# Five small edits to a graph-attention layer on one Trainium2 core: GpSimd shares the normalisation, a missing head is no longer computed, TensorE is fed in a gap, the last store is split

## The chip, the cores and the metric

The kernel runs on one core of one Trainium2 chip, as one program with one launch. The metric is device time in microseconds (us). The engines are named as in the profile: PE is TensorE's matmul, PEld its weight load, DVE is VectorE, ACT is ScalarE, POOL is GpSimd, SP is SyncE, which here only issues transfers.

## The reference, cut to what matters

One layer of graph attention with a layer norm ahead of it, for 8192 nodes, 256 features and 4 heads of 64. `adj` is an 8192x8192 int32 mask (256 MB), and reading it is most of what the kernel moves.

```python
h = maximum(layernorm(x), 0)                  # 8192 x 256
hW = (h @ W).reshape(n, 4, 64)
e_src = einsum('nhd,hd->nh', hW, att[:, :64]);  e_dst = einsum('nhd,hd->nh', hW, att[:, 64:])
scores = leaky_relu(e_src[:, None, :] + e_dst[None, :, :], 0.2)
alpha = softmax(where(adj > 0, scores, -inf), axis=1)
out = x + einsum('ijh,jhd->ihd', alpha, hW).reshape(n, 256)
```

Softmax of a leaky ReLU of a sum splits into two products of exponentials, one for positive sums and one for negative. So the kernel needs no 8192x8192 scores: for each head it makes two 0/1 masks (sum positive and edge present; sum negative and edge present) and multiplies them with two sets of weighted rows, the denominator being one more column.

## The kernel before, in words

All order is written out by hand: each engine has its own instruction list, and semaphores join them. There are three stages.

**Projection (to about 125 us).** Rows are taken 128 at a time, 64 such row blocks r, in 32 pairs t. ACT normalises a row block (`normalise`, L452, Relu with scale and bias, into one of two halves of `hn`), PE transposes it (`transpose_row`, L908), DVE copies it from PSUM (`copy_hT`, L652), PE projects it (`project`, L921) and ACT stores the result (`store_h`, L458). Beside it the first 26 tiles of `adj` are read, turned to bytes by DVE (`convert`, L638), transposed by PE (`transpose_adj`, L901) and stored by ACT (`store_T`, L463). ACT's order within pair t is normalise(2t+2), store_h(2t), normalise(2t+3), store_h(2t+1), a small copy (L479), store_T of the tile before. PE's order is transpose_row(2t+1), project row 2t, transpose_adj, transpose_row(2t+2), project row 2t+1. Normalising block r waits until block r-2 has been transposed out of the same half of `hn`.

**Packing (125 to 198 us).** One maximum over the partitions is made by POOL (`partition_all_reduce`, L373); from it DVE and ACT make the exponentials and POOL scales a part of the table `coef` by 2^-12 (L376). Then ACT, PE, DVE and POOL write weighted rows in 32 x 4 portions, SP stores them to DRAM (`pack`).

**Main loop (198 to 2073 us).** 8 row groups x 4 heads, numbered g, and 4 blocks of 8 steps in each (128 blocks, 1024 steps). Per step ACT and DVE compare (L532, L776), DVE makes the two masks (L791, L799), PE runs 16 matmuls with each (L976), so 32 per step. SP loads the weights of a block into four slots (`refill`, L336; the first ones L303) and the coming tiles of `adj` (L259, a transposing transfer at L326). At the first block of head g, ACT copies the sums of head g-1 out of PSUM (`sums_out`, L556) and DVE finishes head g-1 in six steps (`epilogue`, L838 to L860): join, scale, add, reciprocal, multiply, add to x in `osb`. POOL loads x for each head (`load_x`, L405) and stores the result (`store_out`, L409). At g = 0 there is no head before: the kernel computes an epilogue on a buffer that POOL filled with ones (L396, L414), and throws it away. POOL loads the x of the second head only after that epilogue (L418). The last head's epilogue runs after all matmuls, and POOL stores it by two DMAs of 128 KB.

Of the kernel before, what the change touches and what calls it, by code (L numbers as in the profile page):

```python
# [17 lines left out]
def gat_kernel(nc: bass.Bass, x: bass.AP, adj: bass.AP, W: bass.AP, att: bass.AP, out: bass.AP):  # L18
# [55 lines left out]
    with ctx:  # L74
# [3 lines left out]
        def sem(name):  # L78
            return ctx.enter_context(nc.semaphore(name))
# [85 lines left out]
        hn_rdy = sem("hn_rdy")  # L165
# [30 lines left out]
        fin, pseq, x_ok = sem("fin"), sem("pseq"), [sem("x_ok0"), sem("x_ok1")]  # L196
        x_in, o_st, gate = sem("x_in"), sem("o_st"), sem("gate")
# [50 lines left out]
        def _(sp):  # L248
# [99 lines left out]
            blocks(sp, body)  # L348
            for s in range(NS):
                sp.wait_ge(w_slot[s], 16 * (NI * H * NB + 1))  # L350
# [7 lines left out]
        def _(pool):  # L358
# [4 lines left out]
            pool.memset(coef[:, 0, :, :], 1.0).then_inc(const_rdy, 1)  # L363

            for a, b in ((912, 1168), (1936, 2048)):
# [27 lines left out]

            pool.wait_ge(meta_cp, 3 * H * NCH)
            pool.wait_ge(x32_rdy, H * NCH)
            pool.memset(accs[:, :, :], 1.0).then_inc(out_rdy, 6)  # L396
# [17 lines left out]
            pool.memset(osb[:, 1, :, :], 0.0).then_inc(x_ok[1], 1)  # L414
# [17 lines left out]
            for g in range(NI * H - 2, NI * H):  # L432
                pool.wait_ge(fin, g + 2)
                store_out(g, g % 2)
            pool.wait_ge(o_st, NI * H * 32)
# [3 lines left out]
        def _(act):  # L439
# [7 lines left out]
            def normalise(r):  # L447

                if r % QR == 0:
                    act.wait_ge(rstd_rdy, r // QR + 1)  # L450
                act.wait_ge(hT_ps, r + 1)
                act.activation(hn[:, r % 2, :], hsb[:, r, :], ACT.Relu, bias=nmr[:, r:r + 1],  # L452
                               scale=rstd[:, r:r + 1]).then_inc(hn_rdy, 1)
# [12 lines left out]
            for r in range(2):  # L466
                normalise(r)
            for t in range(NT):
                if t == QR // 2 - 2:
                    act.wait_ge(nmax_rdy, 1)  # L470
                    act.activation(wnorm, wn2, ACT.Sqrt, scale=float(C)).then_inc(nsq_rdy, 1)
                if t % (QR // 2) == 6 and t < NT - QR // 2:
                    deviations(t // (QR // 2) + 1)
                for b in range(2):
                    if t < NT - 1:
                        normalise(2 * t + 2 + b)
                    store_h(2 * t + b)
                bank = 2 + 2 * (t % 2)
                act.activation(sd[:, :, 2 * t:2 * t + 2], acc[:, bank:bank + 2, C:WE].rearrange("p b k -> p k b"),  # L479
                               ACT.Copy).then_inc(sd_rdy, 1)  # L480
                if t - 1 in TILE_AT:
                    store_T(TILE_AT.index(t - 1))
# [15 lines left out]
            for buf in range(2):  # L498
# [3 lines left out]
                           scale=HUGE).then_inc(bias_rdy, 1)  # L502
            act.wait_ge(gg_rdy, 1)
# [70 lines left out]
        def _(dve):  # L574
# [73 lines left out]
            def copy_hT(r, b):  # L648

                dve.wait_ge(hT_ps, r + 3)  # L650
                dve.wait_ge(h_ps, r + 1)
                dve.tensor_copy(hnT[:, b, :], acc[:, b, 0:C]).then_inc(hT_rdy, 1)  # L652
# [76 lines left out]
            dve.wait_ge(const_rdy, 7)  # L729
# [37 lines left out]
            def body(ib):  # L767
                def at_body(odd, g, tb, first, prep=True):
# [36 lines left out]
                    for q in range(BT // 2):  # L805
                        plus_mask(2 * q)
                        if first and q == 3:
                            epilogue(g, odd, 2)
                        plus_mask(2 * q + 1)
                        if first and q == 3:  # L810
                            epilogue(g, odd, 3)
                        minus_mask(2 * q)
                        if first and q == 3:
# [4 lines left out]
                        if first and q == 2:  # L818
# [3 lines left out]
                        if first and q == 2:  # L822
                            epilogue(g, odd, 1)
                        if first and q == 3:
                            epilogue(g, odd, 5)
# [41 lines left out]
            blocks(dve, body)  # L867
            for step in range(6):
                epilogue(NI * H, 0, step)
# [3 lines left out]
        def _(pe):  # L873
# [10 lines left out]
            pe.sem_inc(num_rdy, 1)  # L884
# [5 lines left out]
            pe.wait_ge(const_rdy, 7)  # L890
# [13 lines left out]
            def transpose_row(r, b):  # L904
                pe.wait_ge(hn_rdy, r + 1)
# [48 lines left out]
            pe.wait_ge(lom_rdy, H * NCH + 2)  # L954

# [54 lines left out]
```

## Time and profile before

| | us |
|---|---|
| three runs | 2083.11, 2083.5 (median), 2085.01 |
| the profiled execution | 2085.22 |
| its span, first to last instruction | 2083.3 |
| PE busy | 2009.6 |
| PEld busy | 1962.8 |
| ACT busy | 1944.0 |
| DVE busy | 1864.6 |
| POOL busy | 222.9 |

Busy times are sums of recorded instructions; they overlap within an engine where it pipelines. In a timeline row the columns are start, duration (for a merged row the whole stretch), engine, line, operation, written and read tiles with shapes and, in brackets, how long the engine stood idle before it and what ended that. Tile names are those of the memory: the scratch for `hn` lies in `plus`, `hsb` in `adjT`, the packed rows in `wslot`, `minus` and `raw`, the weighted tables in `accs`.

### The profile page before, as it was taken

To read this page: it belongs to the slowest core of one execution; us is meant where nothing else is said; L and a number is where in the kernel's file an instruction comes from. 1 tells how busy PE (TensorE), PEld (TensorE's weight loads), DVE (VectorE), ACT (ScalarE), POOL (GpSimd) and SP (SyncE) were. 2 spreads that over 40 slices of the span, in tenths; PEclk is the share of its full clock that TensorE was granted. 3 is DMA by queue.
4 is the path that set the end of the run, shared out by engine and by line. 5 is a ranking of instruction groups with operands and counts; after the bars stand their busy time and mean duration, and the time that the engine had idled before them with its cause. 6 is when DMAs were issued, how large, how long until landed. Compare 5 with 4: busy or idle time off the path is not lost.

```text
span 2083.3 us, 91504 instructions
## 1 busy us (share of the span) xinstructions
PE 2009.6 (96%) x33560; PEld 1962.8 (94%) x33560; DVE 1864.6 (89%) x3192; ACT 1944.0 (93%) x2160; POOL 222.9 (11%) x271
## 2 busy tenths in 40 slices
PE   5876999999999999999999999999999999999997
PEld 4654999999999999999999999999999999999997
DVE  6787999999999999999999999999999999998775
ACT  4778999999999999999999999999999999999996
POOL 0047001010000101100000010010001100110000
PEclk9998999999999999999999999999999999999999
DMA  9957999999999999999999999999999999993332
GB/s 333 302 186 286 278 278 275 275 273 271 269 276 281 276 274 280 275 281 271 272 271 273 280 275 283 273 277 274 270 272 272 282 275 275 277 273 104 96 93 74
DMA packets 612001, 535.67 MB, mean 257 GB/s; under 512 B 262528, under 2 KB 525184, under 8 KB 611968
## 3 DMA queue, kind: packets, MB, share of 16 engines
q1 hardware_dynamic: 605824, 518.50, 87.8%
q0 software_dynamic: 6144, 16.79, 2.5%
q8 instruction: 14, 0.23, 0.0%
q14 instruction: 19, 0.16, 0.0%
HBM read 448.34 MB, written 26.54 MB: 228 GB/s over the span
## 4 chain that ended last, share of the span: by engine, by line
PE 92%; ACT 3%; POOL 1%; issue 1%; DMA 1%; DVE 1%; POOLq 0%; SPq 0%; DVEq 0%; ACTq 0%
PE acc L976 89%; PE acc L921 2%; ACT adjT L463 1%; PE acc L908 1%; ACT plus L532 1%; ACT plus L452 1%; ACT adjT L458 0%; DMA pack<-minus 0%; POOL minus L388 0%; POOL wslot L388 0%; POOL raw L388 0%; POOL wslot L385 0%; DMA pack<-wslot 0%; DMA pack<-raw 0%; POOLq L388 0%
## 5 line engine op out<-in xcount | busy, mean ns | idle before, releaser
L532 ACT ACTIVATE plus<-srep,hbias 128x1024 int8<-128x1024 f32 x1664 | 1738.1, 1156 | 9.8 <-PE acc L976 8.8
L976 PE MATMUL acc<-wslot,plus 128*128 128x130 f16 x16384 | 1101.8, 220 | 7.8 <-DVE plus L791 7.7
L976 PE MATMUL acc<-wslot,minus 128*128 128x130 f16 x16384 | 1096.9, 220 | 0.5 <-DVE minus L799 0.5
L976 PEld LDWEIGHTS acc<-wslot,plus 128*128 128x128 fp8e5 x16384 | 971.3, 98 | 15.3 <-issue 8.4
L976 PEld LDWEIGHTS acc<-wslot,minus 128*128 128x128 fp8e5 x16384 | 971.7, 98 | 0.8 <-issue 0.6
L791 DVE SCALAR_TENSOR_TENSOR plus<-plus,wslot,adjT 128x512 uint32<-128x512 uint32 x1024 | 723.9, 745 | 85.5 <-DMA wslot<-pack 65.8
L799 DVE TENSOR_SCALAR minus<-plus 128x512 uint32<-128x512 uint32 x1024 | 398.4, 425 | 35.8 <-PE acc L976 35.5
L776 DVE TENSOR_SCALAR plus<-srep,wslot 128x1024 uint8<-128x1024 f32 x384 | 293.5, 764 | 41.0 <-DMA wslot<-pack 40.8
L645 DVE TENSOR_SCALAR nat<-raw 128x2048 uint8<-128x2048 int32 x230 | 281.9, 1226 | 1.2 <-DMA raw<-in_adj_dram 1.2
L412 POOL COPY hbias<-bias 128x64 f32 x30 | 14.1, 471 | 1474.7 <-DVE osb L860 1474.7
L556 ACT ACTIVATE accs<-acc 128x390 f32<-128x390 f32 (+1 forms) x192 | 71.0, 478 | 62.7 <-PE acc L976 62.7
L405 POOL DMA_DIRECT2D osb<-in_x_dram x64 | 72.2, 1132 | 132.7 <-DMA out_dram<-osb 110.5
L409 POOL DMA_DIRECT2D out_dram<-osb x64 | 73.0, 1145 | 115.1 <-DVE osb L860 101.8
L921 PE MATMUL acc<-minus,plus 128*128 128x264 f32 x256 | 70.0, 397 | 0.1
L921 PEld LDWEIGHTS acc<-minus,plus 128*128 128x128 f32 x256 | 44.7, 195 | 5.4 <-DVE plus L652 0.7
L458 ACT ACTIVATE adjT<-acc 128x256 f32<-128x256 f32 x64 | 24.7, 387 | 24.9 <-PE acc L921 24.9
L945 PE MATMUL acc<-plus,ident 128*128 128x256 f32 x128 | 38.8, 431 | 9.2 <-DVE plus L691 8.3
L838 DVE TENSOR_TENSOR accs<-accs 128x1040 f32<-128x1040 f32 x33 | 40.8, 1235 | 7.7 <-ACT accs L556 7.7
L652 DVE COPY plus<-acc 128x256 f32<-128x256 f32 x64 | 26.8, 419 | 21.2 <-PE acc L908 19.1
L908 PE MATMUL acc<-ident,plus 128*128 128x128 f32 x128 | 26.7, 293 | 19.7 <-ACT plus L452 10.5
L908 PEld LDWEIGHTS acc<-ident,plus 128*128 128x128 f32 x128 | 15.9, 146 | 30.3 <-ACT plus L452 16.4
L843 DVE TENSOR_TENSOR accs<-accs,coef 128x1040 f32<-128x1040 f32 x33 | 40.8, 1236 | 0.0
(108 smaller groups left out, 498.1 us busy)
## 6 DMA issues: line engine op xcount, KB each, us to landing
raw<-in_adj_dram SPq DMA_DIRECT2D x496, 512.0 KB, 4.9
wslot<-pack SPq DMA_DIRECT2D x516, 275.0 KB, 4.4
srep<-srow SPq DMA_DIRECT2D x33, 512.0 KB, 4.7
pack<-wslot SPq DMA_DIRECT2D x16, 550.0 KB, 3.3
adjT<-in_x_dram SPq DMA_DIRECT2D x4, 2048.0 KB, 17.9
srep<-in_adj_dram SPq DMA_DIRECT2D x16, 512.0 KB, 6.1
osb<-in_x_dram POOLq DMA_DIRECT2D x64, 128.0 KB, 5.4
out_dram<-osb POOLq DMA_DIRECT2D x64, 128.0 KB, 4.3
```

What stands on the lines that cost most here:

```text
L405: pool.dma_start(osb[:, buf, b::2, :], rows_of(x_t, g, b)).then_inc(x_in, 16)
L409: pool.dma_start(rows_of(out_t, g, b), osb[:, buf, b::2, :]).then_inc(o_st, 16)
L532: ins = act.activation(cm[:, :, b].bitcast(mybir.dt.int8), srep[:, odd, :], ACT.Identity, bias=hbias[:, odd, r + b:r + b + 1], scale=HUGE)
L556: act.activation(accs[:, first_row:first_row + m, :], acc[:, k, 0:m * GP].rearrange("p (a g) -> p a g", a=m)[:, :, 0:GW], ACT.Copy).then_i ...
L645: dve.tensor_scalar(nat[:, s, :, :], raw[:, s, :, :], 0.0, float(0xF8), ALU.is_gt, ALU.mult).then_inc(nat_rdy, 1)
L776: dve.tensor_scalar(plus[:, tt % NC, :].rearrange("p (f b) -> p f b", b=2)[:, :, 1], srep[:, odd, :], wslot[:, s, XB:PKB].bitcast(f32)[:, ...
L791: dve.scalar_tensor_tensor(out=masked, in0=masked, scalar=wslot[:, s, XB:PKB].bitcast(u32)[:, j:j + 1], in1=adjT[:, ib % 2, tb * BT + tt, ...
L799: dve.tensor_scalar(minus[:, tt % NM, :].bitcast(u32), plus[:, tt % NC, :].bitcast(u32), 1, TWOS, ALU.logical_shift_right, ALU.bitwise_and ...
L838: dve.tensor_tensor(accs[:, :, 0:G1], accs[:, :, 0:G1], accs[:, :, G1:GW], ALU.add).then_inc(added, 1)
L908: ins = pe.transpose(acc[:, b, k * P:(k + 1) * P], hn[:, b, k * P:(k + 1) * P], ident[:, :])
L921: ins = pe.matmul(acc[:, 2 + 2 * u + b, 0:WE], hnT[:, b, k * P:(k + 1) * P], wext[:, k, :], start=(k == 0), stop=(k == KC - 1))
L976: ins = pe.matmul(group(m, i), rows, wts[:, 2 * k + b, m, 0:GW], start=first and tt == 0 and b == 0 and i == rows_in(bank)[0], stop=False, ...
```

## The change

1. Odd row blocks are normalised by POOL (`tensor_scalar`, multiply and add, no Relu) into the second half of `hn`; the Relu of these rows moves to DVE's copy out of PSUM, a `tensor_scalar` with max 0 in place of a copy. Each half has its own semaphore.
2. The epilogue of g = 0, and the fills of `coef`, `accs` and `osb` that it needed, are gone; semaphores are set ahead instead, `fin` among them. For that DVE's first row group is written out as four heads with constant numbers.
3. The scaling of `coef` moves from POOL to ACT.
4. Between packing and main loop PE runs 48 transposes of 128x128 bf16 whose result nobody reads.
5. The last head's epilogue adds and scales in two halves (rows of either mask), ends in two halves, and each is stored by SP as soon as it is done, not by POOL.

```diff
+            for r in range(1, NR, 2):                    # gpsimd, ahead of the all-reduce
+                if r % QR == 1:
+                    pool.wait_ge(rstd_rdy, r // QR + 1)
+                pool.wait_ge(hT_ps, r + 1)
+                pool.tensor_scalar(hn[:, 1, :], hsb[:, r, :], rstd[:, r:r + 1], nmr[:, r:r + 1], ALU.mult,
+                                   ALU.add).then_inc(hn_rdy[1], 1)
             pool.wait_ge(dmax_rdy, 1)
             pool.partition_all_reduce(dmax, cmax, P, bass.bass_isa.ReduceOp.max).then_inc(D_rdy, 1)
-            cf = coef[:, 1:, :, 0]
-            pool.wait_ge(coef_rdy, 1)
-            pool.tensor_scalar(cf, cf, 2.0 ** -12, None, ALU.mult).then_inc(coef_rdy, 1)
...
-            pool.memset(accs[:, :, :], 1.0).then_inc(out_rdy, 6)
-            pool.memset(osb[:, 1, :, :], 0.0).then_inc(x_ok[1], 1)
...
                 for b in range(2):                       # scalar
-                    if t < NT - 1:
-                        normalise(2 * t + 2 + b)
+                    if t < NT - 1 and b == 0:
+                        normalise(2 * t + 2)
                     store_h(2 * t + b)
...
+            act.wait_ge(coef_rdy, 1)
+            act.activation(coef[:, 1:, :, 0], coef[:, 1:, :, 0], ACT.Copy, scale=2.0 ** -12).then_inc(coef_rdy, 1)
             act.wait_ge(gg_rdy, 1)
...
+                if b == 0:                               # vector, copy_hT
+                    dve.tensor_copy(hnT[:, b, :], acc[:, b, 0:C]).then_inc(hT_rdy, 1)
+                else:
+                    dve.tensor_scalar(hnT[:, b, :], acc[:, b, 0:C], 0.0, None, ALU.max).then_inc(hT_rdy, 1)
...
+                        done = first and not (isinstance(g, int) and g == 0)
-                        if first and q == 3:
+                        if done and q == 3:
                             epilogue(g, odd, 2)
...
+            for m in range(2):                           # vector, the last head
+                rows = accs[:, m * IT:(m + 1) * IT, :]
+                dve.wait_ge(out_rdy, NI * H * 6 + 3 * (m + 1))
+                link(dve.tensor_tensor(rows[:, :, 0:G1], rows[:, :, 0:G1], rows[:, :, G1:GW], ALU.add))
+                link(dve.tensor_tensor(rows[:, :, 0:G1], rows[:, :, 0:G1], coef[...], ALU.mult))
+            link(dve.tensor_tensor(pm[:, :, 0, :], pm[:, :, 0, :], pm[:, :, 1, :], ALU.add))
+            link(dve.reciprocal(rden[:, :], pm[:, :, 0, D]))
+            for b in range(2):
+                link(dve.tensor_tensor(num[:, b::2, :], pm[:, b::2, 0, 0:D], rden..., ALU.mult))
+                dve.tensor_tensor(osb[:, 1, b::2, :], osb[:, 1, b::2, :], num[:, b::2, :], ALU.add).then_inc(last_fin, 1)
...
+            for b in range(2):                           # sync
+                sp.wait_ge(last_fin, b + 1)
+                sp.dma_start(out_t[...], osb[:, 1, b::2, :]).then_inc(last_st, 16)
+            sp.wait_ge(last_st, 32)
...
+            pe.sem_inc(num_rdy, 2)                       # tensor, at the start
+            pe.sem_inc(out_rdy, 6)
+            for s in (added, scaled, joined, rden_rdy, fin, x_ok[1]):
+                pe.sem_inc(s, 1)
...
             pe.wait_ge(lom_rdy, H * NCH + 2)
+            for k in range(48):
+                pe.transpose(tp[:, 0, 0:P], identb[:, :], identb[:, :])
```

## Rows read from the trace of the kernel before

**Rows 1.** The page, costliest groups: busy and mean ns, then idle before it.

```profile
L976 PE MATMUL acc<-wslot,plus 128*128 128x130 f16 x16384 | 1101.8, 220 | 7.8 <-DVE plus L791 7.7
```

**Rows 2.** Timeline of one pair of the projection, PE and ACT.

```profile
60.26 0.38 ACT L458 ACTIVATE adjT<-acc 128x256 f32<-128x256 f32 x1 [0.69 <-PE acc L921]
...
61.50 0.61 ACT L452 ACTIVATE plus<-adjT,minus 128x256 f32<-128x256 f32 x1
...
62.17 0.44 PE L908 MATMUL acc<-ident,plus 128*128 128x128 f32 x2 [0.39 <-ACT plus L452]
62.26 0.62 ACT L452 ACTIVATE plus<-adjT,minus 128x256 f32<-128x256 f32 x1
...
62.44 1.06 PE L921 MATMUL acc<-minus,plus 128*128 128x264 f32 x4
...
63.34 0.38 PE L908 MATMUL acc<-ident,plus 128*128 128x128 f32 x2
...
63.54 0.38 ACT L458 ACTIVATE adjT<-acc 128x256 f32<-128x256 f32 x1 [0.66 <-PE acc L921]
```

**Rows 3.** Busy time by engine, ten pairs of the projection, 62 to 94 us.

```profile
62.00:94.00 32.00, 28.16 (x192) 22.60 (x192) 27.37 (x75) 25.18 (x62) 0.00 (x0) 1.00 0.92 297
```

**Rows 4.** POOL's queue at L373 and L376: duration ns min/median/max, first and last start.

```profile
L373 POOLq MODIFY_POOL_CONFIG  x2: 8/8/8, 4.6 to 4.6; - x2
...
L376 POOLq MODIFY_POOL_CONFIG  x2: 83/83/83, 125.4 to 125.5; - x2
```

**Rows 5.** Timeline from projection to packing, 113 to 137 us.

```profile
118.06 0.38 PE L908 MATMUL acc<-ident,plus 128*128 128x128 f32 x2
...
125.09 0.40 POOL L373 PARTITION_ALL_REDUCE small<-small  x1 [120.47 <-DVE small L675]
...
125.96 0.15 DVE L682 TENSOR_SCALAR small<-small 128x4 f32<-128x4 f32 x1
...
131.79 0.63 ACT L504 ACTIVATE accs<-accs 128x512 f16<-128x512 f32 x1 [0.60 <-DVE accs L725]
...
132.56 1.37 POOL L376 TENSOR_SCALAR coef<-coef 128x256 f32<-128x256 f32 x1 [7.07 <-issue]
...
136.02 0.56 POOL L385 COPY wslot<-minus 128x12 uint32 x1 [2.09 <-DVE accs L741]
```

**Rows 6.** Busy time by engine, then PE clock, DMA share, GB/s; first block.

```profile
200.00:205.00 5.00, 2.33 (x22) 2.36 (x23) 3.33 (x6) 5.00 (x6) 1.82 (x2) 0.50 0.97 347
205.00:210.00 5.00, 5.00 (x61) 5.00 (x60) 3.41 (x7) 5.00 (x6) 0.00 (x0) 0.64 0.92 279
```

**Rows 7.** Timeline, end of the first block of the main loop.

```profile
218.27 1.07 PE L976 MATMUL acc<-wslot,plus 128*128 128x130 f16 x16 [1.76 <-DVE plus L791]
...
221.10 1.41 DVE L791 SCALAR_TENSOR_TENSOR plus<-plus,wslot,adjT 128x512 uint32<-128x512 uint32 x2
221.48 3.14 POOL L405 DMA_DIRECT2D osb<-in_x_dram  x2 [19.32 <-DVE osb L860]
...
222.51 1.07 PE L976 MATMUL acc<-wslot,plus 128*128 128x130 f16 x16
```

**Rows 8.** DMA issues of SP from 212.83 us, KB, us to landing.

```profile
wslot<-pack SPq DMA_DIRECT2D x1, 275.0 KB, 7.8
```

**Rows 9.** Timeline of the end.

```profile
2071.52 2.22 ACT L556 ACTIVATE accs<-acc 128x390 f32<-128x390 f32 x6 [11.15 <-PE acc L976]
...
2073.77 1.24 DVE L838 TENSOR_TENSOR accs<-accs 128x1040 f32<-128x1040 f32 x1 [7.67 <-ACT accs L556]
...
2078.02 0.69 DVE L860 TENSOR_TENSOR osb<-osb,num 128x512 f32<-128x512 f32 x1
2079.01 1.49 POOL L409 DMA_DIRECT2D out_dram<-osb  x2 [50.83 <-DVE osb L860]
```

**Rows 10.** Issue to landing: L409 at the end, then L278, SP's 128 KB store at 125.93.

```profile
DMA to landing us min/median/max: 2.4/2.4/2.5
...
DMA to landing us min/median/max: 2.6/2.6/2.6
```

More of the change, by code:

```diff
@@ L348, in _ @@
             blocks(sp, body)
+            for b in range(2):
+                sp.wait_ge(last_fin, b + 1)
+                sp.dma_start(out_t[:, (NI - 1) * (IT // 2):NI * (IT // 2), b, (H - 1) * D:H * D],
+                             osb[:, 1, b::2, :]).then_inc(last_st, 16)
+            sp.wait_ge(last_st, 32)
             for s in range(NS):
@@ L431, in _ @@
                     pool.sem_inc(x_ok[buf], 1)
[L432 to L435, printed above, removed]
+            pool.wait_ge(fin, NI * H)
+            store_out(NI * H - 2, 0)
+            pool.wait_ge(o_st, (NI * H - 1) * 32)
         @block.scalar
@@ L451, in normalise @@
                 act.wait_ge(hT_ps, r + 1)
-                act.activation(hn[:, r % 2, :], hsb[:, r, :], ACT.Relu, bias=nmr[:, r:r + 1],
-                               scale=rstd[:, r:r + 1]).then_inc(hn_rdy, 1)
+                act.activation(hn[:, 0, :], hsb[:, r, :], ACT.Relu, bias=nmr[:, r:r + 1],
+                               scale=rstd[:, r:r + 1]).then_inc(hn_rdy[0], 1)
             def store_h(r):
@@ L465, in _ @@
             deviations(0)
-            for r in range(2):
-                normalise(r)
+            normalise(0)
             for t in range(NT):
@@ L728, in _ @@
             dve.wait_ge(h_rdy, NR + 4)
-            dve.wait_ge(const_rdy, 7)
+            dve.wait_ge(const_rdy, 6)
             dve.wait_ge(sT_st, 16)
@@ L806, in at_body @@
                         plus_mask(2 * q)
-                        if first and q == 3:
+                        done = first and not (isinstance(g, int) and g == 0)
+                        if done and q == 3:
                             epilogue(g, odd, 2)
                         plus_mask(2 * q + 1)
-                        if first and q == 3:
+                        if done and q == 3:
                             epilogue(g, odd, 3)
                         minus_mask(2 * q)
-                        if first and q == 3:
+                        if done and q == 3:
                             epilogue(g, odd, 4)
@@ L817, in at_body @@
                             convert_next(n, q // 2)
-                        if first and q == 2:
+                        if done and q == 2:
                             epilogue(g, odd, 0)
@@ L821, in at_body @@
                             compare(2 * q + 3)
-                        if first and q == 2:
+                        if done and q == 2:
                             epilogue(g, odd, 1)
-                        if first and q == 3:
+                        if done and q == 3:
                             epilogue(g, odd, 5)
@@ L866, in _ @@
             dve.wait_ge(pk_st[1], 16 * (H * NCH // NPB + 1))
-            blocks(dve, body)
-            for step in range(6):
-                epilogue(NI * H, 0, step)
+            at_head, at_body = body(0)
+            for g in range(H):
+                at_head(g, g % 2)
+                at_body(g % 2, g, 0, True)
+                with dve.Fori(1, NB) as tb:
+                    at_body(g % 2, g, tb, False)
+            with dve.Fori(1, NI - 1) as ib:
+                heads(dve, ib, *body(ib))
+            last_block(dve, *body(NI - 1))
+            for m in range(2):
+                rows = accs[:, m * IT:(m + 1) * IT, :]
+                dve.wait_ge(out_rdy, NI * H * 6 + 3 * (m + 1))
+                link(dve.tensor_tensor(rows[:, :, 0:G1], rows[:, :, 0:G1], rows[:, :, G1:GW], ALU.add))
+                link(dve.tensor_tensor(rows[:, :, 0:G1], rows[:, :, 0:G1], coef[:, NI * H, :, m].unsqueeze(2)
+                                       .broadcast_to([P, IT, G1]), ALU.mult))
+            link(dve.tensor_tensor(pm[:, :, 0, :], pm[:, :, 0, :], pm[:, :, 1, :], ALU.add))
+            link(dve.reciprocal(rden[:, :], pm[:, :, 0, D]))
+            dve.wait_ge(x_ok[1], NI * H // 2 + 1)
+            for b in range(2):
+                link(dve.tensor_tensor(num[:, b::2, :], pm[:, b::2, 0, 0:D],
+                                       rden[:, b::2].unsqueeze(2).broadcast_to([P, IT // 2, D]), ALU.mult))
+                dve.tensor_tensor(osb[:, 1, b::2, :], osb[:, 1, b::2, :], num[:, b::2, :], ALU.add).then_inc(last_fin, 1)
         @block.tensor
@@ L889, in _ @@
                 pe.sem_inc(turned[s], 16)
-            pe.wait_ge(const_rdy, 7)
+            pe.wait_ge(const_rdy, 6)
             pe.wait_ge(wext_rdy, KC + 1)
@@ L904, in transpose_row @@
             def transpose_row(r, b):
-                pe.wait_ge(hn_rdy, r + 1)
+                pe.wait_ge(hn_rdy[r % 2], r // 2 + 1)
                 pe.wait_ge(hT_rdy, r + 1)
```

8 lines of the change are left out of this document (2 added, 6 removed).

## The prediction, made before any run of the changed kernel

> **What bounds the kernel now.** I read the page's costliest groups first, then the timelines of the four places that the diff touches. In the main loop TensorE is the bound: its 1024 steps hold 16384 matmuls of each kind, and before all those with the first mask it stood idle 7.8 us in sum [rows 1]. Nothing in the diff alters those matmuls, so what can be won lies outside the steady loop: in the projection (to 125 us), at the turn to packing, in the first block, and behind the last matmul. I sum these four, since all lie one after the other on the way to the end.
>
> **1. Every other row on GpSimd.** What sets the pace of the projection is a ring, and the reader should walk it in [rows 2]. ACT normalises an even row block at 61.50 (0.61); PE waits 0.39 for it and transposes at 62.17; behind that, in PE's order, it projects the odd row at 62.44 (1.06); ACT waits 0.66 for that product, copies it at 63.54, then does the small copy and the tile copy, and only then normalises the next even row block. Round trip: 61.50 to 63.54 is 2.04, and from the copy to the next normalisation, as 60.26 to 61.50 shows, 1.24; together 3.28, and the two copies at 60.26 and 63.54 are 3.28 apart. The normalisation that the change takes away is the one at 62.26. It ends at 62.88 and falls into the time in which ACT waits for 63.54 anyway. So it is not on the ring: without it ACT waits 0.66 + 0.62 and the pair still takes 3.28. Cost and gain: 0. What hides it is that wait of ACT; were it on the ring, its removal could give back at most PE's 0.39 per pair, 9.8 us over the 25 pairs with a tile copy.
>
> GpSimd must deliver in time. Its row block may start when the odd transpose before is out, one period ahead of 63.34, at 60.06 + 0.38 = 60.44, and is needed at 63.34: 2.9 us. No row shows this operation; the nearest is the scaling of 128x256 f32 by GpSimd, 1.37 [rows 5], which stands for the upper bound, with nothing as the lower. Either fits into 2.9. DVE's max in place of a copy reads the same 256 columns from PSUM; I price it like the copy: 0, between nothing saved and one more pass like ACT's 0.38 at 60.26 [rows 2], and off the ring, since the copy of an odd row is used only after the next even transpose.
>
> What of DVE itself? In ten pairs of this stretch it is busy 27.37 of 32 us [rows 3], so it has 0.46 per pair to spare, and whatever GpSimd's new work does to it is hidden up to that. I take 0, and 2 us as the upper bound, from a stall of some 0.55 in 22 pairs (an estimate, 0.09 beyond the 0.46); more is rival C. A rule of the Trainium skill speaks for that rival: by "SBUF — State Buffer", section "Who interferes with whom", GpSimd and VectorE share one port pair, and for some kinds of VectorE instruction whichever comes second waits for the whole of the first.
>
> **2. The all-reduce behind those rows.** Here lies the cost. GpSimd is told twice to change its configuration: at 4.6, ahead of the all-reduce, and at 125.4 to 125.5, behind it [rows 4]. After the second one its next instruction starts only at 132.56, 7.07 after the all-reduce's end [rows 5]. It waited for nothing else by then: ACT wrote what it needs before it went idle at 131.19 (131.79 less 0.60) [rows 5]. So a change takes up to 7.07. The first one was hidden under 120 us of idling. Now 32 row blocks stand between the fills and the all-reduce in GpSimd's list, and if the change of configuration stays next to the all-reduce, it starts behind the last of them. That one starts when the transpose of block 61 is out, 118.06 + 0.38 = 118.44, and ends at 118.9 to 119.8 (a time between 0.5 and 1.37). With 7.07 the all-reduce starts at 126.0 to 126.9 instead of 125.09 and ends 0.40 later, at 126.4 to 127.3; DVE takes its result at 125.96 now. DVE is late by 0.4 to 1.3, and behind this wait stand all of the exponentials and the first packed rows. ACT's exponentials may take up some of it. Bounds: 0 (the configuration was there already) and 1.3; I take **+0.8**. The Trainium skill, "GPSIMD Engine Reference", section "2.1 Instruction dispatch", has a first call to newly loaded code cost about 6 us (5.95), which is less than the gap here. By its figure the all-reduce would start at 124.9 to 125.8, and this term would be about +0.2.
>
> The change back, now ahead of the copies at 136.02, would end by 127.3 + 7.07 = 134.4, and those copies wait for DVE until 135.5 anyway [rows 5]: 0. The scaling that moves to ACT (128x256, at most the 0.61 of [rows 2]) fits into ACT's 0.60 of idling before 131.79: 0; without that gap it would cost up to 0.6.
>
> **3. The first block.** PE's granted clock is 0.50 (1.2 GHz) from 200 to 205, where PE is busy 2.33 of 5 us, and by the mean of 0.64 it rises to 2.4 GHz at about 208.6, after some 6 us without a pause [rows 6]. Then DVE's six operations for the missing head delay the masks, and PE waits 1.76 at 218.27 [rows 7]. Two of these six, 1.24 each like the one at the end [rows 9], stand ahead of the mask it waits for. Without them PE resumes about 2.3 earlier, at 215.96, if it is there by then, which the 48 transposes would see to; two steps later, at 219.6, it would ask for the second block, 2.9 before the 222.51 of now (a step is 1.82: 1016 of them lie between 222.51 and 2071.52 [rows 7, 9]). But another wait takes the place. The weights of the second block are asked for at 212.83 and land 7.8 later, at 220.6 [rows 8], because the DMA engines are 0.92 to 0.97 busy [rows 6]. SP issues them when its own list gets there, which the change does not move. DVE starts the second block at 221.10 now, and could start at 220.7; its first mask would be ready 0.4 earlier. So only 0.4 to 0.9 of the 2.9 stays. Against it: GpSimd loads the second head's x at 221.48 only because it waited 19.32 for that false epilogue [rows 7]; with `fin` set ahead it loads these 256 KB before the weights are in, 0.8 us of traffic at 279 to 347 GB/s [rows 6]. Bounds: -2.9 (the weights come early after all) and +0.4; nearest to the landing row, I take **-0.5**. The transposes alone are worth 0 here, as DVE and the weights come later than PE; if they run at half speed, they take 5.4 us (48 at 0.11, an estimate from 1.82 for 32 matmuls at full speed) and end at about the first mask, with slack behind it: 0. The fills that fall away on GpSimd are hidden under the wait for weights.
>
> **4. The end.** Evictions run 2071.52 to 2073.74, six of them; DVE's six operations run from 2073.77 to 2078.71; GpSimd's two stores are issued from 2079.01, 0.75 each [rows 9]; the second, issued at 2079.76, lands 2.4 later [rows 10], at 2082.15, and the span ends 1.15 after that. After the change, half of the evictions are there at 2072.65. Four passes of half size (0.70, by the 128x512 at 2078.02 [rows 9], plus 0.03 each) end at 2075.57, the join at 2076.3, the reciprocal (0.2) at 2076.5, then four quarter passes of about 0.4 (between half of 0.69 and 0.69) to 2078.2: 0.5 earlier. SP's store is issued some 0.1 later, at 2078.3, and lands after 2.6 like SP's other store of this size [rows 10], at 2080.9: 1.2 earlier. Nine short waits of SP that used to pass beside the tail now follow, some 0.2. Bounds: -1.8 (landing 0.6 quicker) and -0.3; I take **-1.0**.
>
> **Sum.** 0 + 0.8 - 0.5 - 1.0 = -0.7. On the profiled execution of 2085.22 that is 2084.5; this execution stands 1.7 above the median of the three runs, 2083.5, so for a median I say **2082.8**.
>
> **Rivals.**
> A. *The first block keeps its gain.* The weights land earlier, since the DMA engines have more room at 198 to 200, and 2.9 plus up to 1.8 at the end remain, less 0 to 0.8: 2078.8 to 2080.5, say 2079.6. Against it: 7.8 us to land. Chance 0.14, half of it beyond 0.2%.
> B. *ACT is the projection's bound after all*, being 25.18 of 32 busy [rows 3]: 9.8 more, 2073. Against it: the ring adds up without the removed part. Chance 0.06.
> C. *DVE becomes the projection's bound* (slower): each GpSimd row block keeps DVE from starting a conversion for its whole length. It decides from about 0.7 per pair: at 1.37, 0.91 beyond the spare 0.46 in 22 pairs is +20, so 2103. For it: DVE has the least to spare. Against it: only two of DVE's operations per pair are conversions, and GpSimd's start falls on the copy ahead of them. Chance 0.07.
> D. The transposes leave the clock low, or run and win nothing: inside the forecast, as term 3 gives them no part.
>
> **Chances.** The forecast, about no change: 0.73, its own range 2080.3 to 2085.0 (the bounds of the terms, and 1 us for the 2083.11 to 2085.01 of the runs). 0.2% is 4.2 us, about what a measurement can tell here. Faster by more: B and half of A, 0.13, and 0.02 for terms that fall together: 0.15. Slower by more: C, 0.07. Within: 0.78. The range for 8 in 10 takes in most of A: 2079.0 to 2085.4.
>
> **What would show it.** Projection: pairs still 3.28 apart, ACT waiting about 1.3 before L458, PE 0.39 before L908. All-reduce: start at 126 to 127. First block: no waits for DVE's sixth step, but one for the weights at the start of the second block. End: SP's stores about 0.5 before GpSimd's, and the span's end about 1 earlier behind the last matmul. The forecast is wrong if pairs get shorter or longer than 3.28, or if the second block starts before 221.

## The result, and the profile after

After the change the median is 2079.6 us (ten runs, 2077.0 to 2082.13), beside 2083.12 for the kernel before in the same session (ten runs, 2082.2 to 2085.43): a ratio of 0.9978, interval 0.9969 to 0.9986. I had forecast no change that can be told; the kernel became faster by a little over 0.2%. The profiled execution after took 2080.2 us, its span 2078.6. The two traces differ by more than the medians (4.7 us of span beside 3.5), because the execution profiled before lies 2.1 above its median and the one after 0.6; the split below is that of the traces.

I cut both spans at two points: the first matmul of the main loop's second block (the turn to the **steady part**) and the start of the last run of 16 matmuls with the minus mask (its end). The rest, to the end of the span, is called the end. Before: 222.51, 1849.31 and 11.48 us. After: 223.72, 1846.00 and 8.88. So the span's -4.7 is +1.2, -3.3 and -2.6. The largest piece lies in the stretch that the diff does not touch.

The page after, the line that answers to [rows 1] and the weight loads below it (busy and mean ns, then idle before it):

```profile
L1014 PE MATMUL acc<-wslot,plus 128*128 128x130 f16 x16384 | 1096.4, 220 | 5.8 <-DVE plus L799 5.5
...
L1014 PEld LDWEIGHTS acc<-wslot,plus 128*128 128x128 fp8e5 x16384 | 970.4, 98 | 10.0 <-issue 6.9
```

The matmul line lost only 2.0 of idling. The page before had 15.3 us ahead of the weight loads, a line that I had not read:

```profile
L976 PEld LDWEIGHTS acc<-wslot,plus 128*128 128x128 fp8e5 x16384 | 971.3, 98 | 15.3 <-issue 8.4
```

Restricted to 240 to 2060 us, where nothing of the first block counts, first before and then after:

```profile
L976 PEld LDWEIGHTS acc<-wslot,plus 128*128 128x128 fp8e5 x15985 | 946.2, 98 | 7.1 <-issue 0.2
```

```profile
L1014 PEld LDWEIGHTS acc<-wslot,plus 128*128 128x128 fp8e5 x16022 | 948.3, 98 | 3.8 <-issue 0.7
```

In the same stretch 37 more of these loads were done and 3.3 us less were lost, and no releaser is named for any of it. TensorE's code has the first block of a head written out and its other three blocks as three passes of a loop. By the start times of the matmuls, which follow each other at 57 ns, most of the lost time is in pauses of 0.1 to 0.4 us at fixed places. Before, 75 steps are over 75 ns, among them 30 at the first matmul of a head's second block, with which the loop begins (median 148 ns), and 42 at the third matmul of a pass (150 to 170); after, there are 35, the 30 among them and none at the third matmul. (The expectations below count the four blocks of a head as its passes, so that their second pass is this second block.)

**Projection.** After, timeline of one pair (compare [rows 2]), and DVE's busy time over ten pairs ([rows 3]):

```profile
60.13 0.38 ACT L461 ACTIVATE adjT<-acc 128x256 f32<-128x256 f32 x1 [1.18 <-PE acc L955]
60.41 0.56 POOL L382 TENSOR_SCALAR plus<-adjT,minus 128x256 f32<-128x256 f32 x1 [2.12 <-PE acc L942]
...
62.04 0.44 PE L942 MATMUL acc<-ident,plus 128*128 128x128 f32 x2 [0.39 <-ACT plus L455]
...
63.41 0.38 ACT L461 ACTIVATE adjT<-acc 128x256 f32<-128x256 f32 x1 [1.15 <-PE acc L955]
```

```profile
62.00:94.00 32.00, 27.65 (x76) 1.00 0.92 302
```

The copies are 3.28 apart as before; the normalisation taken from ACT has become waiting (0.66 to 1.15).

**All-reduce.** After, GpSimd's change of configuration (its queue; duration ns, first and last start) and the timeline that answers to [rows 4, 5]:

```profile
L385 POOLq MODIFY_POOL_CONFIG  x2: 11/11/11, 119.2 to 119.2; - x2
```

```profile
118.41 0.56 POOL L382 TENSOR_SCALAR plus<-adjT,minus 128x256 f32<-128x256 f32 x1 [2.73 <-PE acc L942]
...
124.40 0.42 DVE L683 TENSOR_REDUCE small<-accs 128x4 f32<-128x256 f32 x1 [1.75 <-ACT accs L481]
...
126.85 0.39 POOL L385 PARTITION_ALL_REDUCE small<-small  x1 [7.88 <-issue]
127.27 0.17 DVE L690 TENSOR_SCALAR small<-small 128x4 f32<-128x4 f32 x1 [1.37 <-POOL small L385]
...
130.97 0.42 ACT L506 ACTIVATE coef<-coef 128x256 f32<-128x256 f32 x1
132.89 0.63 ACT L508 ACTIVATE accs<-accs 128x512 f16<-128x512 f32 x1 [1.51 <-DVE accs L733]
...
135.60 0.69 DVE L749 TENSOR_TENSOR accs<-accs 128x512 f16<-128x512 f32 x1
...
137.30 0.78 POOL L394 COPY wslot<-minus 128x12 uint32 x1 [10.06 <-issue]
```

The operation of DVE that GpSimd's first copy waits for, before:

```profile
134.71 0.68 DVE L741 TENSOR_TENSOR accs<-accs 128x512 f16<-128x512 f32 x1
```

The all-reduce is ready to start at 124.82 and starts at 126.85. GpSimd's first copy is 1.28 later than before: DVE's operation ahead of it ends 0.90 later (136.29 instead of 135.39), and the copy follows it after 1.01 instead of 0.63. Packing ends 1.24 later (ACT's last copy starts at 197.99 instead of 196.75).

**First block.** After, PE and the waits of DVE ahead of it (compare [rows 6, 7]):

```profile
198.65 2.85 PE L992 MATMUL tp<-identb 128*128 128x128 bf16 x48 [0.70 <-ACT raw L520]
...
203.74 1.07 PE L1014 MATMUL acc<-wslot,plus 128*128 128x130 f16 x16 [2.23 <-DVE plus L799]
...
215.62 1.23 DVE L649 TENSOR_SCALAR nat<-raw 128x2048 uint8<-128x2048 int32 x1 [2.45 <-DMA raw<-in_adj_dram]
...
218.47 1.32 PE L1014 MATMUL acc<-wslot,plus 128*128 128x130 f16 x16 [2.55 <-DVE plus L799]
219.59 1.94 PE L1014 MATMUL acc<-wslot,minus 128*128 128x130 f16 x16
221.33 1.65 PE L1014 MATMUL acc<-wslot,plus 128*128 128x130 f16 x16
```

Of PE in two stretches, busy, granted clock, DMA share and GB/s ([rows 6] had 0.50 in the first):

```profile
200.00:205.00 5.00, 2.77 (x49) 1.00 0.93 300
...
215.00:220.00 5.00, 2.45 (x37) 0.91 1.04 259
```

PE starts at 2.4 GHz (1.07 for 16), but waits 2.55 at 218.47 for DVE, which waited 2.45 for raw rows (1.22 before, at 213.11); behind that wait its runs take up to 1.94, as at 1.2 GHz, and the granted clock falls below 1.00.

**Tail.** After, from the last eviction to the end, then SyncE's stores and their landing ([rows 9, 10]):

```profile
2069.42 2.22 ACT L560 ACTIVATE accs<-acc 128x390 f32<-128x390 f32 x6 [11.15 <-PE acc L1014]
...
2070.61 0.70 DVE L890 TENSOR_TENSOR accs<-accs 128x520 f32<-128x520 f32 x1 [6.61 <-ACT accs L560]
...
2075.78 0.42 DVE L899 TENSOR_TENSOR osb<-osb,num 128x256 f32<-128x256 f32 x1
```

```profile
L352 SPq DMA_DIRECT2D out_dram<-osb x2: 389/398/406, 2075.4 to 2076.2; - x2
...
DMA to landing us min/median/max: 2.0/2.0/2.0
```

DVE's last operation ends 6.48 after the start of the last minus run (6.89 before), and the span ends 2.4 after it (4.6 before).

### The profile page after: what moved, and what is told of

Same layout as the page of the kernel before. It is cut to its first block, busy times and chain, and to the rows that moved or that the text cites. A ratio compares the mean times of both kernels' runs of the same rounds, so it can differ in the third digit from the quotient of the medians.

```text
span 2078.6 us, 91550 instructions
## 1 busy us (share of the span) xinstructions
PE 2009.0 (97%) x33608; PEld 1965.5 (95%) x33608; DVE 1861.4 (90%) x3190; ACT 1928.6 (93%) x2129; POOL 229.6 (11%) x297
## 4 chain that ended last, share of the span: by engine, by line
PE 89%; DMA 1%; POOL 1%; issue 1%; DVE 1%; POOLq 0%; SPq 0%; ACT 0%; DVEq 0%; ACTq 0%
PE acc L1014 89%; DMA pack<-raw 1%; DMA pack<-wslot 0%; POOL wslot L397 0%; DMA raw<-in_adj_dram 0%; POOL wslot L394 0%; POOL minus L397 0%; DMA pack<-minus 0%; POOLq L394 0%; POOLq L397 0%; SPq L290 0%; POOL raw L397 0%; POOL raw L394 0%; DVE accs L891 0%; DVE accs L890 0%
## 5 line engine op out<-in xcount | busy, mean ns | idle before, releaser
L942 PE MATMUL acc<-ident,plus 128*128 128x128 f32 x128 | 26.7, 293 | 15.3 <-ACT plus L455 10.4
L979 PEld LDWEIGHTS acc<-plus,ident 128*128 128x128 f32 x128 | 25.0, 217 | 16.0 <-DVE plus L699 9.8
L699 DVE TENSOR_TENSOR plus<-adjT,accs 128x1024 f32 (+1 forms) x32 | 39.0, 1220 | 1.0 <-ACT wslot L515 0.4
```

The source lines that it names most:

```text
L942: ins = pe.transpose(acc[:, b, k * P:(k + 1) * P], hn[:, b, k * P:(k + 1) * P], ident[:, :])
L979: pe.matmul(lows(s)[:, k, :], ident[:, :], x32[:, s, 1, CT * k:CT * (k + 1), :].rearrange("p r g -> p (r g)"), start=True, stop=False, ski ...
```

## The experiments

The three stretches are taken from each profiled execution as above, in us. "Before" runs in every session; ratios are to it.

| kernel | median us | ratio, interval | to second block | steady part | end |
|---|---|---|---|---|---|
| 48 transposes in the gap alone | 2080.85 | 0.9988, 0.9979 to 0.9997 | 221.36 | 1844.97 | 11.47 |
| 48 transposes at the start | 2079.2 | 0.9981, 0.9972 to 0.9990 | 219.82 | 1845.95 | 11.52 |
| after without the 48 | 2089.82 | 1.0028, 1.0017 to 1.0039 | 223.49 | 1855.48 | 8.83 |
| the tail alone | 2081.61 | 0.9987, 0.9978 to 0.9996 | 221.27 | 1849.48 | 8.86 |
| GpSimd rows, scaling on ACT alone | 2085.79 | 1.0002, 0.9993 to 1.0011 | 220.95 | 1849.99 | 11.46 |
| after without GpSimd rows | 2078.35 | 0.9970, 0.9959 to 0.9981 | 219.72 | 1848.07 | 8.91 |
| the same, second x load later | 2078.43 | 0.9967, 0.9955 to 0.9979 | 221.40 | 1847.13 | 8.86 |
| after with 24 transposes | 2081.13 | 0.9981, 0.9971 to 0.9990 | 224.49 | 1845.93 | 8.88 |
| before, 7 idle increments | 2089.74 | 1.0033, 1.0020 to 1.0045 | 219.82 | 1856.04 | 11.54 |
| before, 96 idle increments | 2079.26 | 0.9982, 0.9973 to 0.9991 | 219.98 | 1845.10 | 11.52 |
| before, 128 / 256 / 263 | one run each | | 225.58 / 242.69 / 245.13 | 1845.61 / 1848.63 / 1855.79 | |
| before, 32 / 192 | one run each | | 221.46 / 235.42 | 1845.61 / 1846.41 | |
| tail and 96 idle increments | 2076.8 | 0.9966, 0.9954 to 0.9978 | 220.81 | 1845.16 | 8.83 |

**The transposes, in the gap and elsewhere.** Added to the kernel before at the gap; then at the start of PE's program; then taken out of the kernel after.

```diff
             pe.wait_ge(lom_rdy, H * NCH + 2)
+            for k in range(48):
+                pe.transpose(tp[:, 0, 0:P], identb[:, :], identb[:, :])
```

> Only the 48 transposes in TensorE's gap are added to the kernel before. Main loop means the time from the first matmul of the second block to the start of the last minus run: 1849.31 us in the trace before, 1846.00 in the trace after. Placement (my theory: TensorE's short pauses at the entries of its block loop depend on how many instructions stand ahead of the loop): main loop 1845 to 1847.5, idle time ahead of the block matmuls from 240 to 2060 us about 4 us instead of 7.1. Warm start (rival: it is the full clock that the transposes hold): the same here, main loop about 1846. Other edits (rival: the rewritten VectorE list, the x loads or the stores made the main loop shorter): main loop 1849.3, idle 7.1. All: matmuls of the first block start at full clock (1.07 us for 16), and what the first block gains is under 0.6 us by the wait for VectorE and the weights. Total by the first two about 2080 to 2081, by the third 2082.5 to 2083.

> The kernel before with the same 48 transposes, but at the start of TensorE's program (some 10 us into the span), so that nothing is done in the gap of about 194 to 202 us. Placement: the loop's code is shifted as much as by the 48 in the gap, main loop 1845 to 1847.5, idle ahead of the block matmuls about 4 us, total about 2080 to 2081. Warm start: the first block begins at half clock as before (1.07 us for 8 matmuls rather than 16), main loop 1849.3, total 2083. Other edits: main loop 1849.3, total 2083. If the 48 delay the first projection, up to 5 us is added, seen ahead of 125 us in the trace and taken off.

> The kernel after without the 48 transposes; every other edit stays. Placement: main loop back near 1849.3, idle ahead of the block matmuls about 7 us, total about 2079.6 + 3.3 = 2083. Warm start: the same main loop, 1849.3, total 2083, and it can't be told from placement here. Other edits: main loop 1846.0, total about 2079.6 (the first block is then at half clock and costs under 0.6 us).

The steady part is 1844.97 and 1845.95 with the transposes at either place, and with them at the start the first block still begins at half clock (1.89 for 16 matmuls). So it is not the warm clock. Without them the kernel after is slower than the kernel before, by 0.28%; placement had the sign right, but I expected 1849.3 and it was 1855.48, since pauses then stand at the first matmul of all three passes of the loop (30, 30 and 31 of them). The first block, meanwhile, shows no gain by the clock: with the transposes in the gap alone,

```profile
200.09 1.07 PE L978 MATMUL acc<-wslot,plus 128*128 128x130 f16 x16 [1.65 <-DVE plus L791]
...
210.83 1.23 DVE L645 TENSOR_SCALAR nat<-raw 128x2048 uint8<-128x2048 int32 x1 [2.27 <-DMA raw<-in_adj_dram]
...
215.98 1.45 PE L978 MATMUL acc<-wslot,plus 128*128 128x130 f16 x16 [3.93 <-DVE plus L791]
217.51 1.89 PE L978 MATMUL acc<-wslot,minus 128*128 128x130 f16 x16
```

it starts at full clock, outruns DVE and the raw rows, waits 3.93 and falls back to half. From the end of packing (the start of ACT's last copy) to the second block it took 26.44 (194.92 to 221.36), before 25.76, and 24.49 with the transposes at the start (195.33 to 219.82). In the six traces whose first block has the code of the kernel before and whose start is not put off (before, the tail alone, 7, 32 and 96 idle increments, tail and 96) it took 23.73 to 25.76, so one trace of each can't show an effect of the clock, and the pair of before and after is uncertain by 2 us. In the five traces with edit 2 it took 25.09 to 26.55: nothing was won there, and whether edit 2 costs something stays open, as it was not run alone.

**The tail alone.** Edit 5 on the kernel before.

```diff
-            for step in range(6):
-                epilogue(NI * H, 0, step)
+            for m in range(2):
...
+            for b in range(2):
...
+                dve.tensor_tensor(osb[:, 1, b::2, :], osb[:, 1, b::2, :], num[:, b::2, :], ALU.add).then_inc(last_fin, 1)
```

> Only the tail's edit on the kernel before: VectorE's last epilogue in two halves, each stored by SyncE. Predicted beforehand for this part: -1.0 us (-1.8 to -0.3). From the traces (after 2.60 us shorter from the last minus run to the end): -2.6, VectorE's last operation 0.4 earlier and the end of the span 2.0 to 2.4 instead of 4.6 us after it. Rival: the tail is only shorter when the rest of GpSimd's list is changed too, then under -1. The main loop stays at 1849.3 by placement and warm start, as nothing stands ahead of TensorE's loop that did not before. Total 2080.5 by the traces, 2082.1 by the prediction.

End 8.86 as after, steady part 1849.48 as before: the tail is worth -2.6 in the trace, by itself, and brings nothing else. The edit changes both who issues the stores and when; the two were not run apart.

**GpSimd's rows: alone, and undone.** Edits 1 and 3 on the kernel before; then the kernel after with edit 1 undone; then that with GpSimd's load of the second head's x held back. The diffs of the second and third against the kernel after:

```diff
-            for r in range(1, NR, 2):
...
-                pool.tensor_scalar(hn[:, 1, :], hsb[:, r, :], rstd[:, r:r + 1], nmr[:, r:r + 1], ALU.mult,
-                                   ALU.add).then_inc(hn_rdy[1], 1)
...
-                    if t < NT - 1 and b == 0:
-                        normalise(2 * t + 2)
+                    if t < NT - 1:
+                        normalise(2 * t + 2 + b)
...
```

```diff
             pool.wait_ge(fin, 1)
+            pool.wait_ge(plus_rdy, 9)
             load_x(1, 1)
```

> The kernel before with edit 1 (GpSimd normalises every other row, VectorE clips those while it copies them) and the coefficients scaled on ScalarE instead of GpSimd, and nothing else. Theory (the rows cost what they delay the all-reduce by, and no more): pairs stay at 3.28 us, the all-reduce starts at 126.4 to 126.9 instead of 124.1 to 125.4 (the four kernels without the rows), first block and end 1.0 to 1.7 us later; main loop 1849.3 to 1849.5, as nothing stands ahead of TensorE's loop that did not before; total about 2084.7. Rival (ScalarE's relief comes back somewhere, in the packing or the projection): total 2083.6 or less.

> The kernel after with edit 1 undone: ScalarE normalises all rows again; the 48 transposes, the tail, the head that does not exist and the scaling on ScalarE stay. Theory: the all-reduce is back at 124.1 to 125.4, GpSimd has still to change its configuration behind it, and the end comes 1.0 to 1.7 us earlier; main loop 1846.0 as after (the same instructions stand ahead of TensorE's loop); total about 2078.4, ratio to before 0.9975. Rival (the packing is paced by its stores and loads and takes the delay up): total as after, 2079.6.

> The same as the run before it, and the second head's x is loaded later (GpSimd waits for VectorE's ninth mask of the plus sign first), so that the two 0.26 MB loads are not in the queues while the first block waits for its weights and raw rows. Theory (the loads at 206 us delay what the first block waits for: VectorE waited 2.45 us for raw at 215.62 after against 1.22 at 213.11 before): the second block starts about 1.2 us earlier relative to the first, total 1 us less, about 2077.4. Rival (those waits vary from one execution to the next by more than this, and the x loads don't matter): total as without it, 2078.4.

By themselves the rows change nothing that the times can tell (1.0002, interval 0.9993 to 1.0011, which leaves room for the 1.0 to 1.7 us expected). Undoing them moves 0.9978 to 0.9970, in the expected direction, but the intervals overlap. That the rows put off the all-reduce is plain in the trace of the kernel after without them, its queue and its timeline:

```profile
L379 POOLq MODIFY_POOL_CONFIG  x2: 1/1/1, 15.4 to 15.5; - x2
```

```profile
123.87 0.40 POOL L379 PARTITION_ALL_REDUCE small<-small  x1 [108.66 <-DVE small L675]
134.59 0.56 POOL L388 COPY wslot<-minus 128x12 uint32 x1 [10.33 <-DVE accs L741]
```

The change of configuration is back at 15.4, under 108.66 us of waiting, and the all-reduce follows DVE at once. In the four kernels with the rows it started at 125.50 to 126.85 with 7.49 to 7.88 of "issue" ahead of it, in the ten without them and without a later start at 123.87 to 125.40. Counted from the end of DVE's maximum, which it waits for, these are 1.63 to 2.03 us in the four and 0.14 in all the others. The later x load brought nothing (0.9967 beside 0.9970; from the first matmul to the second block 20.35 us beside 18.52, and DVE still waited 3.44 for raw rows, beside 3.19), so my theory that these loads hold up the first block falls.

The steady part missed in both: 1848.07 and 1847.13, where the same code ahead of the loop had let me expect 1846.0. The pauses of the loop are those of the kernel after (30 at the second block, none at the third matmul). What is longer are waits in a few blocks: in the first of the two a step of 1.24 us near 286.6 us and nine instead of three long steps at the 65th matmul of a second block, where the next slot of weights begins, together 2.0 us. So the steady part differs by some 2 us from one execution to another at the same place of the code, and the fixed pauses tell the placement more surely than its length.

**Fewer transposes in the kernel after.**

```diff
-            for k in range(48):
+            for k in range(24):
```

> The kernel after with 24 transposes in the gap instead of 48. The main loop was 1846.0 with 48, 1855.5 with none, and the runs so far say that it goes by what stands ahead of TensorE's loop. Placement as a question of where the loop's code falls: the pauses stand at fixed matmuls of a pass, and the main loop is 1845 to 1856, without having to lie in the middle; a pattern of pauses of its own (other matmuls than the first) would speak for it. Rival (fewer pauses the more work stands in the gap): in the middle, about 1850.7. Total 2079.6 plus the main loop's difference from 1846.0.

The steady part is 1845.93, not the middle: the pauses don't go by the amount of work.

**Instructions that do nothing.** The kernel before, and n increments of a semaphore that nobody waits for, at the start of PE's program.

```diff
             pe.sem_inc(lom_rdy, 2)
+            for _ in range(n):
+                pe.sem_inc(idle, 1)
```

> The kernel before, and at the start of TensorE's program seven more increments of a semaphore that nobody waits for: as many instructions as edit 2 adds there, and no work at all. Placement: the pattern of pauses of the kernel after without its 48 transposes, 30 at the first matmul of each of the three passes of the block loop, main loop about 1855.5 instead of 1849.3 to 1850.0, total about 2083.5 + 6 = 2089.5. Rival (the pauses of that kernel come from edit 2's other changes, such as VectorE's list or the semaphores' order): main loop 1849.3 to 1850.0 with before's pattern, total as before.

> The kernel before and 96 such increments: as many instructions as 48 transposes if each of those is a weight load and a matmul, without work on the array. Placement: the pattern of the kernel with 48 transposes early, 30 pauses at the first matmul of the second pass and hardly others, main loop 1845 to 1846, total about 2080, the first block at half clock as before. Rival (the transposes matter as work): main loop 1849.3 to 1850.0, total as before.

> The kernel before and 128 such increments. If the pattern repeats with the place of the code and its period divides 128 instructions, before's own pattern is back (30 pauses at the first matmul of the second pass and some 40 at the third matmul of the passes), main loop 1849.3 to 1850.0. If the period is longer or there is none, another pattern: that of the 48 transposes (1845 to 1846) or of the seven increments (1855.5).

Seven idle instructions make the kernel 0.33% slower, 96 make it 0.18% faster. The weight loads from 240 to 2060 us, with 7 and with 96:

```profile
L979 PEld LDWEIGHTS acc<-wslot,plus 128*128 128x128 fp8e5 x15936 | 941.3, 98 | 12.2 <-issue 10.1
```

```profile
L979 PEld LDWEIGHTS acc<-wslot,plus 128*128 128x128 fp8e5 x16032 | 948.9, 98 | 2.8
```

And two consecutive runs of 16 at the turn to the third block of a head, with 7 and with 96:

```profile
1052.94 1.07 PE L979 MATMUL acc<-wslot,minus 128*128 128x130 f16 x16
1053.97 1.07 PE L979 MATMUL acc<-wslot,plus 128*128 128x130 f16 x16
```

```profile
1047.87 1.07 PE L979 MATMUL acc<-wslot,minus 128*128 128x130 f16 x16
1048.78 1.07 PE L979 MATMUL acc<-wslot,plus 128*128 128x130 f16 x16
```

1.03 from start to start where 0.91 is the rule: PE shows as busy, and no wait is named. With 128 the pattern is that of 96, not that of none, so that a period of 128 or of a part of it is out; a longer one was left open.

> The kernel before and 256 increments of the idle semaphore. The Trainium skill, "Runtime: NRT & Kernel Launch", section "Instruction fetch mechanics", says that an engine's instructions are refilled in blocks of 256. If the pauses come from where the loop falls in such blocks, the whole pattern of the kernel before returns, since the loop lies one whole block further on: 30 pauses at the first matmul of the second pass and some 40 at the third matmul of the passes, main loop 1849.3 to 1850.0. Rival (no period of 256): the pattern of 96 or 128 increments, main loop 1845.1 to 1845.6, or that of seven, 1855.5 to 1856.0. The start is later by some 10 us either way, as 128 increments already moved the all-reduce from about 124.6 to 129.96, so its total says nothing.

> The kernel before and 256 + 7 increments. Period of 256: the slow pattern of seven increments returns, pauses at the first matmul of all three passes, main loop 1855.5 to 1856.0. Rival (no such period, or the slow pattern belongs to few increments alone): main loop 1845 to 1850.

> The kernel before and 32 increments, between seven (1856.0) and the 55 instructions that stand ahead in the kernel after with 24 transposes (1845.9). By the place of the code one of the patterns seen, 1845 to 1856; nothing so far says which. It tells how far the slow pattern reaches.

> The kernel before and 192 increments, between 128 (1845.6) and 256. By the place of the code one of the patterns seen, or one without the 30 pauses at the first matmul of the second pass, which would be 1842 to 1843; nothing so far says which.

With 256 the kernel before's own pattern is back (30 pauses at the first matmul of the second block, 38 at the third matmul of the passes, medians 147 and 150 to 169 ns, as with none), with 263 that of seven (28 to 31 at the first matmul of each pass of the loop, medians 378, 134 and 99). The weight loads show it, first 256, then 263:

```profile
L979 PEld LDWEIGHTS acc<-wslot,plus 128*128 128x128 fp8e5 x15993 | 946.7, 98 | 6.7 <-issue 0.2
```

```profile
L979 PEld LDWEIGHTS acc<-wslot,plus 128*128 128x128 fp8e5 x15920 | 940.2, 98 | 14.7 <-issue 12.9
```

At 32, 96, 128 and 192 the pauses at the third matmul and those of the later passes are gone; no number tried removes the 30 at the second block. All these places follow a jump back in the code. The 30 belong to the heads 2 to 31, whose loop is reached by the outer loop's jump; in the first and the last head it is reached without one, and there the step is 56 or 57 ns, in the traces before and after and with 7, 96, 256 and 263.

The Trainium skill, "Runtime: NRT & Kernel Launch", section "Instruction fetch mechanics", says that an engine's instructions are refilled in blocks of 256 and that a taken branch whose target is not in the window has to wait for its fetch. The period of 256 and the place behind a jump agree. That it is a fetch which PE waits for, no row here shows.

**What won, put together.** The kernel before with edit 5 and 96 idle increments, and nothing else.

> The kernel before with the two things that have won alone: the tail's edit and 96 increments of an idle semaphore at the start of TensorE's program. No GpSimd rows, no transposes in the gap, the head that does not exist is still worked on. Theory (the two add up, and edits 1 to 4 are worth nothing or less apart from the place of the code): main loop 1845 to 1846, end of the span 2.0 to 2.4 us after VectorE's last operation, total about 2083.6 - 4.3 - 2.0 = 2077, ratio 0.9965 to 0.997, faster than the kernel after by about 2 us. Rival (the tail's new SyncE instructions or VectorE's longer list change the pattern of pauses too): main loop 1849 or more, total 2080 or more.

The median is 2076.8 us, the ratio 0.9966: faster than the kernel before. Without edits 1 to 4 its median is 2.8 below that of the kernel after; the two were not run in one session, and their intervals to the kernel before overlap (0.9954 to 0.9978 and 0.9969 to 0.9986).

## Why the prediction was wrong

My 2082.8 lay 3.2 above the median of 2079.6, which is also below the forecast's own range, 2080.3 to 2085.0. That range was narrower than the bounds of its terms: in full they add up to -4.7 and +3.4. The time is that of rival A, but by chance: the first block kept nothing.

- **The step that failed** is "Nothing in the diff alters those matmuls, so what can be won lies outside the steady loop". The steady part, to which I gave no term, became 3.3 us shorter. The diff puts seven semaphore increments and 48 transposes (48 weight loads and 48 matmuls) ahead of PE's loop, and the place of the loop among the instructions alone, with no work added, gives 1845.1 (96 idle), 1849.3 (none) or 1856.0 (seven). It was shown by adding instructions that do nothing, and by taking the 48 out of the kernel after: +0.5% against it, by 1.0028 and 0.9978.
- **The end** was mis-sized: -1.0 forecast and -1.8 as its bound, -2.6 measured, alone as well. DVE's part was right (-0.4; I said -0.5). SyncE's store landed in 2.0 instead of the 2.6 of its other store, and the span ended 0.4 after the landing (2076.2 + 2.0 to 2078.6), where I carried over 1.15 from GpSimd's and added 0.2 for SyncE's last waits.
- **All-reduce:** the mechanism was right, the configuration changes behind the last row block. The start, 126.85, lies in the forecast 126.0 to 126.9, and DVE is 1.3 late (my upper bound; I took 0.8). The change back, which I thought hidden by 134.4, took 10.06 and let the copies start at 137.30, which is 0.4 of their 1.28; together +1.2 at the end of packing, where I said +0.8. (The wait that was to hide it ended at 135.39, not at 135.5.) By the figure of 5.95 us in the Trainium skill, "GPSIMD Engine Reference", section "2.1 Instruction dispatch", the all-reduce would have started at 124.9, an estimate from the last row block's end at 118.97: here the measurement, 7.49 to 7.88, decides. In the total, the rows' cost could not be told from nothing.
- **First block:** -0.5 forecast, -0.03 measured in the pair (25.73 instead of 25.76 from the end of packing), with the 2 us of uncertainty said above. That another wait takes the place was right, and DVE's start of the second block, 221.88, is 0.46 earlier against packing's end, as worked out. But a wait for raw rows came ahead of the one for weights, and after it PE was at half clock, so that the last runs took 1.94 and 1.65 instead of 1.07 and used the gain up. That the transposes alone win nothing there (rival D) is what their own run shows, by the same uncertain lengths.
- **Projection:** right. Pairs at 3.28, ACT's wait 1.15 to 1.18 (about 1.3 forecast), PE's 0.39; rivals B and C did not come. GpSimd's row block takes 0.56, so DVE's 27.65 of 32 instead of 27.37 stayed within its spare time.

## What to carry to other kernels

In a loop that one engine fills, a change ahead of the loop can shift where its code falls and cost or win more than the edits themselves: before a small difference is put down to an edit, add a few idle instructions to the other kernel and see how far its time moves. Read the idle time ahead of the weight loads beside that of the matmuls, and count starts per stretch, since pauses of 0.1 us in a pipelined engine hide in busy time. Holding a clock up is worth something only where the engine is what is late next.

## What the runs showed that I had not expected

- The place of PE's loop, with a period of 256 instructions, moved the steady part between 1845.0 and 1856.0 us, 0.6%.
- In the four kernels with the rows GpSimd took 7.5 to 7.9 us from its last row block to the all-reduce, and 10.06 us from the all-reduce back to a plain copy.
- 128 idle increments at the start of PE's program put the all-reduce off to 129.96; with 96 it stood at 124.75, among the 123.87 to 125.40 of the others, so those were hidden.
- A last store of half the rows issued by SyncE let the span end 2.4 us after VectorE, GpSimd's 4.6.
